# A six-convolution pipeline: another turn order at both ends, other hands and plain turns, later weights and a separate W2

## The diff under test

The last 42 and first 54 turns get another order (a few neighbours change places), four tables that go with them change, convolution 3's weights are asked for at turn (2, 0) and not (1, 0), and W2 leaves the packed small constants and gets a load of its own. CONSTANT_AT moves a one-column matmul by four turns. (0, 0) and (0, 3) in PLAIN change nothing, as convolution 0 shares only from its step 11; (2, 8), (4, 22) and (4, 23) become plain. The new load dictionaries give the same loads at the same turns for these tables.

```diff
-SHARED_AT = {(2, 6): 3, (4, 0): 0, (4, 23): 1}
+SHARED_AT = {(2, 6): 3, (4, 0): 0, (4, 23): 1, (2, 29): 1, (2, 30): 0, (0, 8): 3, (4, 25): 3, (0, 30): 1}
-PLAIN = ((0, 2), (0, 30), (2, 0), (2, 1), (2, 30), (4, 1), (4, 27), (4, 29), (4, 30), (4, 31))
+PLAIN = ((0, 0), (0, 2), (0, 3), (0, 30), (2, 0), (2, 1), (2, 8), (2, 30), (4, 1), (4, 22), (4, 23), (4, 27), (4, 29), (4, 30), (4, 31))
-ROWS_LEAD = {0: 5, 30: 5, 29: 7, 28: 11}
+ROWS_LEAD = {0: 5, 30: 7, 29: 7, 28: 11, 27: 7, 25: 7, 31: 3}
-HANDS = {'ACT': ((0, 0), (0, 3), (0, 4), (1, 0), (1, 2), (1, 3), (1, 4), (1, 11), (1, 28), (2, 0), (2, 1), (2, 2), (3, 0), (3, 28), (3, 30), (4, 1), (4, 23), (4, 28), (4, 30)), 'DVE': ((0, 1), (0, 2), (0, 5), (1, 1), (1, 7), (1, 30), (3, 27), (4, 24), (4, 29), (4, 31))}
+HANDS = {'ACT': ((0, 0), (0, 2), (0, 4), (1, 0), (1, 2), (1, 3), (1, 11), (1, 28), (2, 0), (2, 1), (2, 2), (2, 3), (2, 28), (2, 29), (2, 31), (3, 0), (3, 28), (4, 1), (4, 23), (4, 28), (4, 30)), 'DVE': ((0, 1), (0, 5), (1, 1), (1, 4), (1, 7), (1, 30), (2, 30), (3, 3), (3, 27), (4, 24), (4, 29), (4, 31))}
-WEIGHTS_AT = {(1, 0): 3, (1, 3): 4, (1, 5): 5}
+WEIGHTS_AT = {(1, 3): 4, (2, 0): 3, (1, 5): 5}
-SUMMED_AT = {(1, 1): 0, (1, 0): 2, (3, 0): 4}
+SUMMED_AT = {(1, 1): 0, (1, 0): 2, (3, 1): 4}
-FILL = '000011012210321003210432104321054321054321054321045321'
-DRAIN = '054231054321543215432154325234345345454555'
+FILL = '000110012210321003210432104320154321054321054321045312'
+DRAIN = '054231054321543215432154235234345344554555'
-SMALL = (("conv_bias", CONVS), ("w1", 1), ("b1", 1), ("out_bias", 1), ("scalars", 3), ("w2", Q))
+SMALL = (("conv_bias", CONVS), ("w1", 1), ("b1", 1), ("out_bias", 1), ("scalars", 3))
-CONSTANT_AT = 3
+CONSTANT_AT = 7
             load_far(COPIED + 1)
             load_weights(2)
+            sp.dma_start(w2[:, :], w2_in).then_inc(w2_loaded, 16)
             sp.wait_ge(padded, 1)
...
             def constant():
 
+                pe.wait_ge(w2_loaded, 16)
                 pe.wait_ge(unreached_made, 1)
```

More of the change, by code:

```diff
@@ L29 @@
 SHARED_STEP = 2
-SHARED_AT = {(2, 6): 3, (4, 0): 0, (4, 23): 1}
+SHARED_AT = {(2, 6): 3, (4, 0): 0, (4, 23): 1, (2, 29): 1, (2, 30): 0, (0, 8): 3, (4, 25): 3, (0, 30): 1}
 PLAIN_FIRST = 11
 PLAIN_LAST = 31
-PLAIN = ((0, 2), (0, 30), (2, 0), (2, 1), (2, 30), (4, 1), (4, 27), (4, 29), (4, 30), (4, 31))
+PLAIN = ((0, 0), (0, 2), (0, 3), (0, 30), (2, 0), (2, 1), (2, 8), (2, 30), (4, 1), (4, 22), (4, 23), (4, 27), (4, 29), (4, 30), (4, 31))
 ROWS_SPREAD = (0, 0, 1, 1)
-ROWS_LEAD = {0: 5, 30: 5, 29: 7, 28: 11}
+ROWS_LEAD = {0: 5, 30: 7, 29: 7, 28: 11, 27: 7, 25: 7, 31: 3}
 DEFER = True
-HANDS = {'ACT': ((0, 0), (0, 3), (0, 4), (1, 0), (1, 2), (1, 3), (1, 4), (1, 11), (1, 28), (2, 0), (2, 1), (2, 2), (3, 0), (3, 28), (3, 30), (4, 1), (4, 23), (4, 28), (4, 30)), 'DVE': ((0, 1), (0, 2), (0, 5), (1, 1), (1, 7), (1, 30), (3, 27), (4, 24), (4, 29), (4, 31))}
-WEIGHTS_AT = {(1, 0): 3, (1, 3): 4, (1, 5): 5}
+HANDS = {'ACT': ((0, 0), (0, 2), (0, 4), (1, 0), (1, 2), (1, 3), (1, 11), (1, 28), (2, 0), (2, 1), (2, 2), (2, 3), (2, 28), (2, 29), (2, 31), (3, 0), (3, 28), (4, 1), (4, 23), (4, 28), (4, 30)), 'DVE': ((0, 1), (0, 5), (1, 1), (1, 4), (1, 7), (1, 30), (2, 30), (3, 3), (3, 27), (4, 24), (4, 29), (4, 31))}
+WEIGHTS_AT = {(1, 3): 4, (2, 0): 3, (1, 5): 5}
+NEAR_AT = {}
+FAR_AT = {}
 LARGE_AT = (1, 4)
@@ L101, in rows_turn @@
     return max(TURN[5, m - (2 if m > LATE else 1)], TURN[5, m] - ROWS_LEAD.get(m, 6))
+NEAR_LOADS, FAR_LOADS = {}, {}
+for m in range(COPIED + 1, STEPS):
+    NEAR_LOADS.setdefault(max(TURN[0, m - NEAR[0]], NEAR_AT.get(m, 0)), []).append(m)
+for m in range(COPIED + 2, STEPS):
+    freed = TURN[1, m - FAR[0]] if m >= FAR[0] else TURN[0, m - COPIED - 2]
+    FAR_LOADS.setdefault(max(freed, FAR_AT.get(m, 0)), []).append(m)
 X_SUMS_AT = {min(TURN[0, k - 2] + SUMS_LATER[0], TURN[0, k - 1] - 1): k for k in range(PLAIN_FIRST, PLAIN_LAST + 1)}
@@ L163, in seam, with conv_kernel @@
     return L == CONVS and (h, f // 2, k, t) == (1, 1, STEPS - 1, 1)
-def conv_kernel(nc, x, weights, small, large, out):
+def conv_kernel(nc, x, weights, small, w2_in, large, out):
     with ExitStack() as ctx:
@@ L182, in conv_kernel @@
                 at += n
-        bias_sb, w1, b1, out_bias, scalars, w2 = (parts[n] for n, _ in SMALL)
+        bias_sb, w1, b1, out_bias, scalars = (parts[n] for n, _ in SMALL)
         row_sb, dist_sb = (parts[n] for n, _ in LARGE)
@@ L190, in conv_kernel @@
         shared_sb = sb("shared_sb", [P, 2, 2, PLANE])
+        w2 = sb("w2_sb", [P, Q])
         hidden = sb("hidden", [P, TILES, COLS])
@@ L198, in conv_kernel @@
         ps = ctx.enter_context(nc.psum_tensor("ps", [P, 8, COLS], F32))
-        small_in, large_in = sem("small_in"), sem("large_in")
+        small_in, large_in, w2_loaded = sem("small_in"), sem("large_in"), sem("w2_loaded")
         weights_in = [sem(f"weights_in{c}") for c in range(CONVS)]
@@ L383, in _ @@
             load_weights(1)
-            for k in range(COPIED + 1, NEAR[0]):
-                load_near(k)
             load_far(COPIED + 1)
             load_weights(2)
+            sp.dma_start(w2[:, :], w2_in).then_inc(w2_loaded, 16)
             sp.wait_ge(padded, 1)
@@ L390, in _ @@
                 L = c + 1
[L391 to L396, removed]
+                for m in NEAR_LOADS.get(j, ()):
+                    if m >= NEAR[0]:
+                        sp.wait_ge(conv_done[0], m - NEAR[0] + 1)
+                    load_near(m)
                 if j in X_FAR_SUMS_AT:
@@ L404, in _ @@
                     keep(L)
[L405 to L409, removed]
+                for m in FAR_LOADS.get(j, ()):
+                    if m >= FAR[0]:
+                        sp.wait_ge(conv_done[0], m - FAR[0] + 1)
+                        sp.wait_ge(near_made[2], m - FAR[0] + 1)
+                    load_far(m)
                 if L < CONVS and k == STEPS - 1:
@@ L919 @@
         "weights": np.stack([tiles_of(w, c) for c, (w, _) in enumerate(convs)], 1),
+        "w2_in": constants["w2"].reshape(P, Q),
         "small": np.concatenate([constants[n].reshape(P, -1) for n, _ in SMALL], 1),
```

## The program it belongs to

```python
for n in range(3):
    h = relu(conv3x3(x, w1[n]) + b1[n])
    x = conv3x3(h, w2[n]) + b2[n] + x
rel  = tril(i - j)                       # 512 x 512
pos  = maximum(rel.max(-1), abs(L_multiplier * init_L))
nd   = log(abs(c * rel) + 1) / (log(abs(c * pos) + 1) + 1e-6)
bias = relu(nd[..., None] * W1 + b1) @ W2 + b2
out  = x + bias.transpose(2, 0, 1)
```

## Where the time went without the edit

| | before |
|---|---|
| median of 3 runs | 519.09 us |
| profiled execution, its time / span of its slowest core | 518.15 / 516.2 us |
| spans of the eight cores | 511.4 to 516.2 us |
| busy: PE, VectorE, ScalarE, GpSimd | 98%, 74%, 73%, 73% |
| first convolution matmul | 8.31 us |
| last matmul ends | 511.6 us |
| idle that a wait explains on PE, 0 to 150 us | 6.6 us |
| the same, 400 us to the end | 1.1 us |

### Profiler output for the unedited kernel

The page is one execution under the profiler, slowest core; times in us unless marked ns, Lnnn a source line. Parts: engine busy times, 40 slices in busy tenths (PEclk is TensorE's granted clock), DMA queues, the critical chain, the costliest instruction groups (busy, mean ns, idle before and its releaser), DMA issues. The chain is left out here.

```text
span 516.2 us, 28196 instructions; the slowest of 8 cores (511.4 to 516.2 us)
## 1 busy us (share of the span) xinstructions
PE 503.9 (98%) x12696; PEld 323.6 (63%) x12696; DVE 380.2 (74%) x475; ACT 375.0 (73%) x450; POOL 374.6 (73%) x358
## 2 busy tenths in 40 slices
PE   8989999999999999999999999999999999999996
PEld 3545655455545455566666777778787457777564
DVE  3465597788779888888888888888887668874333
ACT  2756877767867777877777778787777786688793
POOL 2433687788885988888898888888988687776420
PEclk9999999999999999999999999999999999999999
DMA  8983732243244333334433332444121121111124
GB/s 225 237 250 93 198 98 93 88 143 113 99 147 130 117 131 125 96 137 147 147 108 134 136 115 97 146 147 146 57 99 61 43 64 45 43 65 66 43 105 146
DMA packets 20088, 60.36 MB, mean 117 GB/s; under 512 B 3616, under 2 KB 4384, under 8 KB 19968
## 3 DMA queue, kind: packets, MB, share of 16 engines
q1 hardware_dynamic: 19680, 58.10, 34.8%
q10 hardware_dynamic: 288, 0.46, 0.3%
HBM read 35.15 MB, written 18.16 MB: 103 GB/s over the span
## 5 line engine op out<-in xcount | busy, mean ns | idle before, releaser
L506 PE MATMUL ps<-near,w 64*32 64x512 f32 (+1 forms) x5432 | 461.6, 478 | 1.3 <-issue 1.3
L506 PE MATMUL ps<-far,w 64*32 64x512 f32 (+1 forms) x5432 | 458.5, 478 | 2.7 <-issue 2.3
L544 POOL COPY far<-near 32x1028 f32<-32x1028 f32 x285 | 309.1, 1085 | 111.2 <-ACT near L622 55.9
L506 PEld LDWEIGHTS ps<-near,w 64*32 64x32 f32 x5432 | 226.0, 106 | 90.2 <-issue 59.9
L506 PEld LDWEIGHTS ps<-far,w 64*32 64x32 f32 x5432 | 210.2, 106 | 70.4 <-issue 51.3
L622 ACT ACTIVATE near<-near 128x1024 f32<-128x1024 f32 x76 | 80.7, 1062 | 96.1 <-DVE near L732 95.0
L732 DVE TENSOR_TENSOR near<-ps,shared_sb 128x1024 f32<-128x1024 f32 x76 | 99.8, 1313 | 61.4 <-ACT shared_sb L614 51.8
L766 DVE SCALAR_TENSOR_TENSOR near<-ps,small_sb,far 128x512 f32<-128x512 f32 x128 | 90.8, 757 | 25.9 <-PE ps L506 25.5
L800 DVE TENSOR_REDUCE near_sums<-near 128x512 f32<-128x1024 f32 x77 | 96.7, 1257 | 5.8 <-DVE near L766 5.3
L632 ACT ACTIVATE far<-near 128x1024 f32<-128x1024 f32 x76 | 80.6, 1061 | 2.4
L604 ACT ACTIVATE hidden<-large_sb,small_sb 128x512 f32<-128x512 f32 (+56 forms) x116 | 70.2, 660 | 0.1
(11 more groups left out here) (39 smaller groups left out, 128.2 us busy)
## 6 DMA issues: line engine op xcount, KB each, us to landing
out<-far SPq DMA_DIRECT2D x31, 514.0 KB, 4.2
near<-x SPq DMA_DIRECT2D x29, 514.0 KB, 5.2
far<-x SPq DMA_DIRECT2D x29, 514.0 KB, 3.9
far_sums<-near_sums SPq DMA_DIRECT2D x80, 64.0 KB, 2.1
near<-x SPq DMA_DIRECT2D x12, 128.5 KB, 5.2
far<-kept SPq DMA_DIRECT2D x10, 128.5 KB, 2.5
w<-weights SPq DMA_DIRECT2D x5, 192.0 KB, 7.8
kept<-near SPq DMA_DIRECT2D x14, 64.2 KB, 3.6
```

The source lines that it names most:

```text
L506: mm = pe.matmul(tile, w_sb[c][half(h), i, t, cut, :], src[half(h), f // 2, first:first + count], start=start, stop=stop)
L544: nc.gpsimd.tensor_copy(out=far(L, k)[q, :, :], in_=near(L, k + 1)[q, :, :]).then_inc(quads_in(L, k), 16)
```

## A guess before measuring

The prediction took TensorE to bound the kernel. Recovering 3.5 us of some 11 us lost in the two ends, against 1.3 us of added plain-turn work, gave -3.5 + 1.3 = -2.2 us: 517 us, range 512 to 521.

## Measured

About level: a run takes 0.48% more time than it did.

In 20 runs each the changed kernel took 520.45 us (median, 518.79 to 522.7) and the kernel before 518.0 us (516.41 to 520.55): a ratio of 1.0048, 95% interval [1.0035, 1.0061]. On another occasion, with 12 more runs of the changed kernel, the ratio was 1.0022 [0.9999, 1.0045]. Executions that one die disturbed are left out of every ratio and median. The profiled execution after took 519.17 us; its slowest core, core 1, spans 517.2 us.

The account below looks back on a forecast made before the run.

Parts of the forecast that it names:

- The columns: Three shared turns become plain: 16 matmuls of 256 columns each, 3 x 16 x 27 ns = 1.3 us more on TensorE.
- a third of the loss, 3.5 us, is recovered: In the kernel's two ends: estimated recovery, 3.5 us, from some 11 us of lost TensorE time.
- Lost time in the two ends: Before 150 and after 400 us: some 11 us of TensorE time that another order and other hands can reach.
- The strongest way to slower: Convolution 1 starts 2.6 us earlier; TensorE waits there and in the drain, stall and low clock stay: 522 us.
- the stall near 35 us: Most of 4.6 us lost from 30 to 50 us; DMA at 0.77, granted clock of 0.66 behind costs 1.4 us more.
- the later weights or the shifted hands: Near 35 us: the stall goes only if 192 KB of weights asked for later, or shifted hands, free it.

## Looking back

### Why the prediction was wrong

**The main cause.** The change moved the time that TensorE loses in waits from some turns to others and did not lessen it, and it put 1.29 us of columns on top. The lost time of all turns summed is 13.9 and 15.5 us in two traces of the kernel before and 15.2 and 15.1 us in two of the changed kernel. The new order of the turns makes waits of its own: put alone into the kernel before, it made it slower by a ratio of 1.0033 [1.0013, 1.0053]. All the rest without the order gave 1.0002 [0.998, 1.0023], on a chip where the full change gave 1.0022 [0.9999, 1.0045]. These two intervals overlap, and the medians are 520.85 and 521.24 us. That the order alone costs time is shown; how much of the whole 2.45 us is its part, and whether undoing it would win that back, is not.

**The columns: right.** The prediction put 1.3 us on three shared turns made plain. They add 96 matmuls of 256 columns and take 48 products of sums away, 48 x 27 ns = 1.29 us, and between the two pages TensorE's instructions rise from 12,696 to 12,744.

**The step that failed: "a third of the loss, 3.5 us, is recovered".** Nothing was, by the sums above. Waits were taken away, 1.4 us each at turns (2, 1) and (4, 5), 0.65 at (2, 26) and 0.8 at (5, 26), and as many came: 1.1 us in and ahead of the first turns of convolution 1, 1.15 at (4, 6), 0.6 at (5, 0), 0.45 at (3, 2), 0.3 at (2, 30) and about 1 at (4, 30). Not all that came is the order's: the 0.45 us at (3, 2) stayed with both old orders put back and is absent with the new order alone, so it belongs to another part of the change, which no run singles out. Lost time in the two ends was read as a stock to draw on. These runs show it as what engines that hand over in a fixed order leave, and moving a turn moved the wait. That 520.45 us still lies within the range of 512 to 521 us is luck: the time moved the other way.

**How the new order makes the wait at (4, 6).** In the fill's last two turns convolution 1 now comes ahead of convolution 2. VectorE in the changed kernel, by its timeline (start, length, operation, idle before); L775 makes a residual level, L741 is the add of a shared product:

```profile
149.20 1.40 DVE L775 SCALAR_TENSOR_TENSOR near<-ps,small_sb,far 128x512 f32<-128x512 f32 x2
150.83 1.25 DVE L809 TENSOR_REDUCE near_sums<-near 128x512 f32<-128x1024 f32 x1 [0.23 <-DVE near L775]
152.01 1.39 DVE L775 SCALAR_TENSOR_TENSOR near<-ps,small_sb,far 128x512 f32<-128x512 f32 x2
153.54 1.59 DVE L792 COPY far<-near 128x1026 f32<-128x1026 f32 x1
155.05 1.25 DVE L809 TENSOR_REDUCE near_sums<-near 128x512 f32<-128x1024 f32 x1
156.20 1.39 DVE L741 TENSOR_TENSOR near<-ps,shared_sb 128x1024 f32<-128x1024 f32 x1
```

ScalarE in the same timeline:

```profile
152.92 0.66 ACT L623 ACTIVATE shared_sb<-ps,small_sb 128x512 f32<-128x512 f32 x1
153.60 1.06 ACT L651 ACTIVATE far<-near 32x1028 f32<-32x1028 f32 x1
157.63 1.06 ACT L631 ACTIVATE near<-near 128x1024 f32<-128x1024 f32 x1 [2.97 <-DVE near L741]
158.72 1.06 ACT L641 ACTIVATE far<-near 128x1024 f32<-128x1024 f32 x1
159.68 0.67 ACT L623 ACTIVATE shared_sb<-ps,small_sb 128x512 f32<-128x512 f32 x1
```

Two residual levels, (3, 7) and (1, 11), stand back to back on VectorE, so the add of (2, 9), read out at 152.92, starts at 156.20. ScalarE's queue is in order: it stands idle 2.97 us for that add, does its two levels, and only then reads the shared bank again, at 159.68. Until then TensorE can't write its next shared product. This is TensorE's waits view after, 150 to 517 us (total, times, longest):

```profile
PE ps L515 <- POOL far L553: 1.5, 1, 1.5
PE ps L515 <- ACT shared_sb L623: 0.6, 1, 0.6
```

VectorE in the changed kernel with the old FILL:

```profile
151.10 1.41 DVE L775 SCALAR_TENSOR_TENSOR near<-ps,small_sb,far 128x512 f32<-128x512 f32 x2
152.74 1.26 DVE L809 TENSOR_REDUCE near_sums<-near 128x512 f32<-128x1024 f32 x1 [0.23 <-DVE near L775]
155.62 1.42 DVE L741 TENSOR_TENSOR near<-ps,shared_sb 128x1024 f32<-128x1024 f32 x1 [1.62 <-ACT shared_sb L623]
156.76 1.53 DVE L775 SCALAR_TENSOR_TENSOR near<-ps,small_sb,far 128x512 f32<-128x512 f32 x2
```

The add now lies between the two residual levels, and VectorE even waits for it. The turn (4, 6) loses 0.01 us.

**The first turns: the mechanism came, its price did not.** The strongest way to slower that was named, convolution 1 started before its far level is handed on, with a wait there and again in the drain (522 us by its sum), happened: the first three turns of convolution 1 lose 2.0 us against 1.3 before, and 0.4 us more goes at the start of the first of them, in the row of (0, 2), where the kernel before loses nothing. The changed kernel's waits of TensorE, 0 to 150 us:

```profile
PE ps L515 <- issue: 1.7, 4, 0.9
PE ps L515 <- POOL far L553: 1.5, 3, 0.7
PE ps L529 <- DVE hidden L825: 1.5, 1, 1.5
PE ps L515 <- POOL far L569: 0.7, 1, 0.7
```

But the stall near 35 us, in turn (2, 1), which this way to slower had as staying, fell from 2.8 to 1.3 us, and both kernels start the turn behind it, (1, 3), at 38.8 us (the mean of the cores in the first trace of each). The prediction said that the later weights or the shifted hands might free this stall. With the new order alone, and weights and hands as before, it was 1.83 us; with weights and hands changed and the orders old it was 2.68 us, as before. What ends it isn't settled: most of it is idle time for which the profile shows no wait. The prediction had also read its size from one core. In the profiled execution of the kernel before the turn loses 4.9 us on the core that was read, 0.8 to 4.9 us over the eight cores and 2.7 as their mean, and the granted clock from 30 to 50 us is 0.91 on two cores and 1.00 on six.

**The plain turns: a new wait that no term of the sum had.** Put alone into the kernel before, the three plain turns took 2.1 us of waits away for 1.29 us of columns and should have gained; the time came out at 1.0006 [0.9985, 1.0026]. One thing that took the gain is a store of the drain that lands later, for a reason that the last section shows. ScalarE's next copy waits for it, and TensorE for what ScalarE makes behind that copy. This is the chain that ended last in that kernel (start, length):

```profile
483.81 5.58 DMA out<-far
...
489.56 0.10 ACT far L680
...
490.52 1.48 ACT hidden L604 x2
492.00 1.05 ACT near L627
493.06 1.14 issue
494.20 2.55 PE ps L506 x16
```

In the kernel before, the same stretch of that chain is TensorE's own work. TensorE's idle time ahead of turn (5, 28), which the measure puts into the row (4, 30), is 0.50 us in the kernel before and 2.38 us with the three plain turns alone:

```profile
494.21 1.06 PE L506 MATMUL ps<-near,w 64*32 64x512 f32 x8 [0.50 <-issue]
494.20 1.08 PE L506 MATMUL ps<-near,w 64*32 64x512 f32 x4 [2.38 <-issue]
```

A further 1.2 us went at (2, 1), 3.91 against 2.73 us on the same chip, which no run explains.

**The drain: two waits, of which either hides the other.** In the changed kernel (4, 30) also comes a turn earlier, ahead of (5, 27), and TensorE waits inside it for GpSimd's copy into the far level, on all eight cores (the 1.5 us row above). With this pair of turns alone put back in the changed kernel that wait is gone, and on all eight cores TensorE is idle 1.3 to 2.0 us ahead of (5, 28), behind the late store. TensorE's waits view of that run, 480 to 505 us:

```profile
PE ps L515 <- issue: 1.5, 1, 1.5
```

With both causes, as in the changed kernel, 0.35 us of the late store's wait is left, in the row of (5, 27). So the row (4, 30) hardly tells them apart: 1.95 us with both causes, 2.01 and 1.89 with the late store alone (the pair put back, both old orders put back), 1.69 and 1.71 with the new neighbours alone (the plain turns undone, the order alone).

### What to carry to other kernels

Where one order drives several in-order engines, take the engines' queues turn by turn before trusting a swap: two long jobs of one engine back to back delay the short one that releases the next buffer, some turns later. Count the loss of each turn (its length less its streamed columns), since busy shares hide it, and look for waits that a change creates before crediting those it removes, and for the wait that stands behind the one removed. More work on the bounding engine is worth it only if the wait it removes is longer and nothing behind it was timed to fit.

### What the runs showed of the hardware

Instruction loads share the DMA engines with a store, and a few more matmuls move them. ScalarE's copy of the last far level of convolution 4 needs the buffer that the store of step 26 empties. The kernel before, 484 to 491 us:

```profile
q1 hardware_dynamic: 144, 0.53, 18.7%
q8 instruction: 1, 0.02, 1.1%
...
out<-far SPq DMA_DIRECT2D x1, 514.0 KB, 3.6
```

The changed kernel, 484 to 492 us:

```profile
q1 hardware_dynamic: 144, 0.53, 16.6%
q8 instruction: 1, 0.02, 0.7%
q14 instruction: 1, 0.01, 0.5%
...
out<-far SPq DMA_DIRECT2D x1, 514.0 KB, 4.8
```

The same store, alone in its window, lands 4.8 us after its issue and not 3.6. ScalarE waits for it, by its waits view: before, 483 to 490 us

```profile
ACT far L680 <- DMA out<-far: 0.9, 1, 0.9
```

and after, 486 to 492 us

```profile
ACT far L689 <- DMA out<-far: 2.2, 1, 2.2
```

and with the three plain turns alone, 486 to 492 us

```profile
ACT far L680 <- DMA out<-far: 2.9, 1, 2.9
```

In the packets of the traces, an instruction packet of 16,384 bytes takes 0.9 to 2.2 us there. In the four traces of kernels without the three plain turns it starts 2.2 to 2.8 us after the store's issue, when the store's packets have ended (2.3 us, on one core 2.45) or are about to, on all 32 cores. In the six traces with them it starts 0.8 to 2.1 us after the issue, on all 48 cores, and the store's last packets end at 3.5 to 4.7 us: 90% of the packets are done by 2.4 us, and the rest follow one after another, 0.16 us each, as from one DMA engine that was held. Undoing the plain turns in the changed kernel moved the load back out of the store. That the load is TensorE's is inferred: the profile's page has 100 such packets, 1.64 MB, and TensorE has 25,488 of the 28,276 instructions.

The Trainium skill, "Runtime: NRT & Kernel Launch", section "Instruction fetch mechanics", says that a sequencer fetches its program in 16 KiB blocks by a DMA queue of its own, a cost that is mostly hidden. The packets here are of that size; this one was not hidden, since ScalarE waited 1.3 us longer for the store it held up, and with the three plain turns alone TensorE stood idle 1.9 us longer behind it. "DMA: Bandwidth & Descriptors" in the Trainium skill, section "Queues, rings and completion order", says that a DMA engine goes round its queues and finishes a packet before it switches; the last packets of the store, late behind one packet of 0.9 to 2.2 us, agree.

The kernel before had medians of 518.0, 521.91 and 520.11 us on three occasions, the last two on two different chips: they differ by more than the two kernels do. The turn losses of both kernels, in the traces of two of these occasions, repeated to 0.3 us.
